# Flamingo layer: probabilities turned by transposing transfers, VectorE's head list reordered

## The diff under test

TensorE no longer turns the probabilities. ScalarE writes the high half of each query tile (`pq_hi`, 128x1601 float16, padded to 1664) as soon as the exponential is there, GpSimd subtracts the low half of the first tile, VectorE that of the second, and SyncE issues four transposing transfers for a head, from SBUF to SBUF, into `pt_hi` and `pt_lo`, which are now held twice. The scores go through four banks, and the product with the context has one start wait for a head. The lists of steps are new; VectorE's begins with the second tile's low half. The last head's product with the context runs inside the next batch's key norms, the tokens of a batch are normalised and transposed one batch ahead instead of all at the start, and GpSimd splits one weight chunk between two of its subtractions. In the diff, `S` and `N` are score chunks, `D` the product with the context, `V` the output product, `T` a scaled chunk, `M` a bias, `L` the low half, `R` the denominators, `O` the output's halves, `A` the addition to the tokens.

```diff
-    PE_STEPS = "C0 S4 V C1 D0 C2 S5 S6 D1 C3 D2 C4 S7 D3 C5 D4 N0 N1 C6 D5 N2 D6 N3"
-    ACT_STEPS = "H0 H1 H2 X0 H3 H4 H5 H6 X1 O"
-    DVE_STEPS = "L0 M0 A L1 T4 L2 T5 T6 L3 L4 T7 M1 L5 N0 L6 N1 N2 N3 O"
-    PE_END = "C0 V C1 D0 G0 C2 D1 G1 C3 D2 G2 C4 D3 G3 C5 D4 G4 C6 D5 G5 D6 G6"
-    ACT_END = "H0 H1 G0 H2 G1 H3 G2 H4 G3 H5 G4 H6 G5 O G6"
-    DVE_END = "L0 A L1 G0 L2 G1 L3 G2 L4 G3 L5 G4 L6 G5 O G6"
-    PE_LAST = "C0 V C1 D0 P0 C2 D1 P1 C3 D2 P2 C4 D3 C5 D4 P3 C6 D5 D6"
-    ACT_LAST = "H0 H1 P0 H2 P1 H3 P2 H4 H5 P3 H6 O"
-    DVE_LAST = "L0 A L1 P0 L2 P1 L3 P2 L4 L5 P3 L6 O"
+    PE_STEPS = "S4 S5 S6 V S7 D0 D1 D2 N0 D3 D4 D5 N1 D6 D7 D8 N2 D9 D10 D11 N3 D12"
+    DVE_STEPS = "L T0 R T1 T2 T3 M0 O T4 T5 A T6 T7 M1"
+    PE_LAST = "V P0 P1 P2 P3 Q"
+    ACT_LAST = "P0 P1 P2 P3 Q"
+    DVE_LAST = "L R O A P0 P1 P2 P3 Q"
+    PE_END = "V G0 G1 G2 G3 G4 G5 G6"
+    ACT_END = "G0 G1 G2 G3 G4 G5 G6"
+    DVE_END = "L R O A G0 G1 G2 G3 G4 G5 G6"
...
+        O_PS = [bank[6][:, u * SQ:(u + 1) * SQ] for u in range(2)]
...
+            def transposes(b, h, u):
+                n = b * H + h
+                sp.wait_ge(s_pv, n + 1)
+                for q in range(QT):
+                    sp.wait_ge(s_hi, 2 * n + q + 1)
+                    sp.sem_inc(paced_sp, 1)
+                    sp.dma_start_transpose(pt_hi[:, u, q, :, :], pq_hi[q][:, :]).then_inc(pt_ld[u][q], 16)
+                    sp.wait_ge(s_lo1 if q else s_lo0, n + (3 if q else 1))
+                    sp.sem_inc(paced_sp, 1)
+                    sp.dma_start_transpose(pt_lo[:, u, q, :, :], pq_lo[q][:, :]).then_inc(pt_ld[u][q], 16)
 
...
+                with sp.Fori(0, H // 2 - 1) as j:
                     for u in range(2):
-                        load_rk(b, 2 * j + u, u)
+                        load_rk(b, 2 * j + 2 + u, u)
+                        transposes(b, 2 * j + u, u)
+                for u in range(2):
+                    transposes(b, H - 2 + u, u)
...
+            def p_lo0(n, u):
+                pool.wait_ge(s_hi, 2 * n + 1)
+                pool.sem_inc(paced_pool, 1)
+                pool.tensor_tensor(pq_lo[0][:, 0:KV], SP[u][0][:, :], pq_hi[0][:, 0:KV], ALU.subtract).then_inc(s_lo0, 1)
...
-                def tr(h, u, g):
+                def pv(h, u, t):
                     n = b * H + h
-                    if g == 0:
-                        pe.wait_ge(s_exp, n * 2 + 4)
-                    last = {0: -1, 1: -3, 2: -2}.get(g, g - 3)
-                    pe.wait_ge(s_lo, n * 7 + last + 8)
-                    for s in range(2):
-                        t = 2 * g + s
-                        if t < NKT:
-                            r = KROWS[t]
-                            for q in range(QT):
-                                m = pe.transpose(T_BANK[g % 3][0:r, s * SQ + q * P:s * SQ + (q + 1) * P],
-                                                 SP[u][q][:, t * P:t * P + r], ident[:, :])
-                    m.then_inc(s_tr, 1)
-
-                def pv(h, g):
-                    n = b * H + h
-                    pe.wait_ge(s_lo, n * 7 + g + 8)
-                    if g == 0:
+                    if t == 0:
                         pe.wait_ge(s_ol, n + 1)
                         pe.wait_ge(rq_guess, 2 * b + 2)
-                    for s in range(2):
-                        t = 2 * g + s
-                        if t < NKT:
-                            r = KROWS[t]
-                            m = splits3(pe, O_BANK[:, 0:SQ], (ctx_hi[0:r, t, :], ctx_lo[0:r, t, :]),
-                                        (pt_hi[0:r, g, s, :], pt_lo[0:r, g, s, :]), start=(t == 0), stop=(t == NKT - 1))
-                    m.then_inc(s_pv, 1)
+                        for q in range(QT):
+                            pe.wait_ge(pt_ld[u][q], 16 * (n - u) + 64)
+                        pe.sem_inc(paced_pe, 1)
+                    r = KROWS[t]
+                    m = splits3(pe, O_PS[u].rearrange("p (q c) -> p q c", q=QT), (ctx_hi[0:r, t, :], ctx_lo[0:r, t, :]),
+                                (pt_hi[0:r, u, :, t, :], pt_lo[0:r, u, :, t, :]), start=(t == 0), stop=(t == NKT - 1))
+                    if t == NKT - 1:
+                        m.then_inc(s_pv, 1)
 
                 def vo(h):
                     n = b * H + h
...
+                def last_pv():
+                    for t in range(NKT):
+                        pv(H - 1, 1, t)
...
-                def p_hi(h, g):
+                def p_hi(h, u, q):
                     n = b * H + h
-                    act.wait_ge(s_pv, n * NG + g + 1)
-                    act.wait_ge(s_tr, n * NG + g + 1)
-                    for r, w in group_parts(g):
-                        m = act.activation(pt_hi[0:r, g, w, :], T_BANK[g % 3][0:r, :].rearrange(
-                            "p (s q) -> p s q", s=2)[:, w, :], ACT.Copy)
...
+                    act.wait_ge(pt_ld[1 - u][q], 16 * (n + u) + 32)
+                    act.wait_ge(s_exp, 2 * n + q + 3)
+                    act.activation(pq_hi[q][:, 0:KV], SP[u][q][:, :], ACT.Copy).then_inc(s_hi, 1)
+
+                def ot_hi_of(h, u):
+                    n = b * H + h
+                    act.wait_ge(s_pv, n + 3)
+                    act.wait_ge(s_vo, n + 1)
+                    act.activation(ot_hi[:, :], O_PS[u], ACT.Copy, scale=1.0 / P_SCALE).then_inc(s_oh, 1)
+
+                def probabilities(h, u):
+                    for q in range(QT):
+                        exps(h, u, q)
+                        p_hi(h, u, q)
+
+                def head(h, u):
+                    probabilities(h + 1, 1 - u)
+                    ot_hi_of(h, u)
...
+                        if not among_first(h, 2):
+                            dve.wait_ge(s_lo0, n - 1)
+                    if k == 4:
+                        dve.wait_ge(s_lo1, n + 1)
                     dve.wait_ge(s_sc, 8 * n + k + 1)
                     dve.sem_inc(paced_dve, 1)
-                    dve.tensor_tensor_reduce(SP[u][q][:, c0:c0 + cn], S_BANK[SCORE_BANK[k]][:, 0:cn],
+                    dve.tensor_tensor_reduce(SP[u][q][:, c0:c0 + cn], S_BANK[k % 4][:, 0:cn],
...
-                def p_rest(h, g):
+                def p_lo1(h, u):
                     n = b * H + h
-                    dve.wait_ge(s_hi, n * NG + g + 1)
-                    for r, w in group_parts(g):
-                        m = dve.tensor_tensor(pt_lo[0:r, g, w, :], T_BANK[g % 3][0:r, :].rearrange(
-                            "p (s q) -> p s q", s=2)[:, w, :], pt_hi[0:r, g, w, :], ALU.subtract)
-                    m.then_inc(s_lo, 1)
+                    dve.wait_ge(s_hi, 2 * n + 2)
+                    dve.tensor_tensor(pq_lo[1][:, 0:KV], SP[u][1][:, :], pq_hi[1][:, 0:KV], ALU.subtract).then_inc(s_lo1, 1)
...
-                def head(h, u, more=True, add=True, steps=DVE_STEPS):
+                def head(h, u, add=True, steps=DVE_STEPS):
                     for step in steps.split():
                         kind, i = step[0], int(step[1:] or 0)
                         if kind == "T":
                             scaled(h + 1, 1 - u, i)
-                        elif kind == "N" and more:
-                            scaled(h + 2, u, i)
                         elif kind == "M":
                             bias(h + 1, i)
                         elif kind == "L":
-                            p_rest(h, i)
-                        elif kind == "O":
-                            ot_rest(h, u)
+                            p_lo1(h, u)
+                        elif kind == "R" and add:
+                            denominators(h - 1, 1 - u)
+                        elif kind == "O" and add:
+                            ot_rest(h - 1, 1 - u)
                         elif kind == "A" and add:
...
-                    scaled(1, 1, k)
+                if not last:
+                    dve.wait_ge(xt_ps, b + 1)
+                    tokens_norm(b + 1)
...
```

More of the change, by code:

```diff
@@ L134, in flamingo_layer @@
         rs_rows = sb("rs_rows", [HG, SQ], F32)
+        rq = sb("rq", [P, QT, H], F32)
+        nrq = sb("nrq", [P, QT, H], F32)
+        mx4 = sb("mx4", [P, QT, 4], F32)
+        mx = sb("mx", [P, QT], F32)
+        nbias = sb("nbias", [P, QT], F32)
+        psum_p = sb("psum_p", [P, 2, QT], F32)
+        rden = sb("rden", [P, QT], F32)
         att = ExitStack()
@@ L425, in _ @@
             pool.memset(upto[:, :, :], 1.0).then_inc(c_done, 1)
-            n = 10
+            for t in range(QT):
+                pool.memset(pq_hi[t][:, KV:KPAD], 0.0).then_inc(c_done, 1)
+                pool.memset(pq_lo[t][:, KV:KPAD], 0.0).then_inc(c_done, 1)
+            n = 10 + 2 * QT
             pool.wait_ge(c_done, n)
@@ L436, in _ @@
                                    ).then_inc(w_split, 1)
[L439 to L467, removed]
@@ L470, in _, with load_weights @@
-            with pool.Fori(0, B) as b:
+            assert KT * F2 % CHUNK == 0 and CHUNK % DM == 0 and CHUNKS % 2 == 0 and 2 * CHUNKS <= H and E == B
```

(97 more changed lines are left out.)

166 lines of the change are left out of this document (77 added, 89 removed).

## The computation

```python
def _L0_xattn_ref(hidden_states, encoder_hidden_states, Wq, Wk, Wv, Wo, gq, gk):
    ...
    q = (hidden_states @ Wq).reshape(B, Sq, H, D)
    k = (encoder_hidden_states @ Wk).reshape(B, Skv, H, D)
    v = (encoder_hidden_states @ Wv).reshape(B, Skv, H, D)
    q = rmsnorm(q, gq)
    k = rmsnorm(k, gk)
    scores = jnp.einsum('bqhd,bkhd->bhqk', q, k) * scale
    attn = jax.nn.softmax(scores, axis=-1)
    out = jnp.einsum('bhqk,bkhd->bqhd', attn, v)
    out = out.reshape(B, Sq, H * D)
    return out @ Wo
...
x = x + jnp.tanh(g_xattn[0]) * _L0_xattn_ref(_layernorm(x, axis=-1), ctx_1024, ...)
x = x + jnp.tanh(g_ffn[0]) * _L0_ffn_ref(_layernorm(x, axis=-1), ...)
```

## Where the time went without the edit

| | |
|---|---|
| time, median of 3 (lowest, highest) | 2493.39 us (2493.02, 2494.09) |
| profiled execution: time, span | 2493.76 us, 2492.2 us |
| TensorE busy | 2328.5 us, 93% |
| VectorE busy | 1912.6 us, 77% |
| ScalarE busy | 1475.9 us, 59% |
| GpSimd busy | 324.0 us, 13% |
| transfers | 180.29 MB, mean 72 GB/s |
| chain that ended last, by engine | PE 78%, ACT 8%, issue 7%, DVE 5% |

### One profiled run, no edit

The page is one execution under the profiler, slowest core; times in us unless marked ns, Lnnn a source line. Parts: engine busy times, 40 slices in busy tenths (PEclk is TensorE's granted clock), DMA queues, the critical chain, the costliest instruction groups (busy, mean ns, idle before and its releaser), DMA issues.

```text
span 2492.2 us, 59203 instructions
## 1 busy us (share of the span) xinstructions
PE 2328.5 (93%) x16437; PEld 1592.9 (64%) x16437; DVE 1912.6 (77%) x5246; ACT 1475.9 (59%) x2608; POOL 324.0 (13%) x590
## 2 busy tenths in 40 slices
PE   4999999999999999999999999999999998999897
PEld 3467755776477756776477756776577756776564
DVE  6778886888788887888788877888688788886433
ACT  3755575556655575556655675557655674555332
POOL 2130003100230013100220013000220012300202
PEclk6999999999999999999999999999999999999998
DMA  5041103210131103210131104210221002324212
GB/s 197 24 132 70 53 1 102 89 61 27 43 117 66 53 1 111 87 66 14 60 113 66 40 1 133 79 65 1 82 104 57 36 24 99 126 90 170 101 56 79
DMA packets 61463, 180.29 MB, mean 72 GB/s; under 512 B 6912, under 2 KB 34704, under 8 KB 60176
## 3 DMA queue, kind: packets, MB, share of 16 engines
q1 hardware_dynamic: 51152, 146.01, 16.6%
q0 software_dynamic: 10176, 32.51, 4.0%
HBM read 153.30 MB, written 25.20 MB: 72 GB/s over the span
## 4 chain that ended last, share of the span: by engine, by line
PE 78%; ACT 8%; issue 7%; DVE 5%; ACTq 1%; DMA 1%; SPq 0%; DVEq 0%
PE bank L281 21%; PE bank L282 19%; PE bank L283 19%; PE bank L692 15%; ACT sp L974 5%; PE bank L620 2%; DVE pt_lo L1283 1%; ACT pt_hi L982 1%; PE bank L646 1%; DVE sp L1258 1%; DMA qp_lo<-in_L_xattn_Wo_dram 1%; DVE ht_lo L1451 1%; PE bank L813 0%; DVE xn L1128 0%; PE bank L557 0%
## 5 line engine op out<-in xcount | busy, mean ns | idle before, releaser
L982 ACT ACTIVATE pt_hi<-bank 128x512 f16<-128x512 f32 (+1 forms) x896 | 505.6, 564 | 633.4 <-PE bank L692 633.0
L1283 DVE TENSOR_TENSOR pt_lo<-bank,pt_hi 128x512 f16<-128x512 f32 (+1 forms) x896 | 580.3, 648 | 171.8 <-ACT pt_hi L982 171.1
L1258 DVE CUSTOM_DVE_ANT_0 sp<-bank,rk_bcast 128x400 f32<-128x400 f32 (+1 forms) x1024 | 563.2, 569 | 37.1 <-PE bank L283 34.8
L692 PE MATMUL bank<-ident,sp 128*128 128x128 f32 (+1 forms) x3328 | 516.4, 275 | 42.2 <-ACT sp L974 42.2
L281 PE MATMUL bank<-pt_hi,ctx_hi 128*128 128x256 f16 (+1 forms) x1664 | 455.5, 274 | 29.2 <-DVE pt_lo L1283 21.9
L974 ACT ACTIVATE sp<-sp,nbias,rq 128x1601 f32<-128x1601 f32 x256 | 438.7, 1714 | 51.6 <-DVE nbias L1276 51.6
L692 PEld LDWEIGHTS bank<-ident,sp 128*128 128x128 f32 (+1 forms) x3328 | 388.2, 141 | 111.7 <-issue 89.1
L283 PE MATMUL bank<-pt_hi,ctx_lo 128*128 128x256 f16 (+1 forms) x1664 | 453.3, 272 | 0.0
L282 PE MATMUL bank<-pt_lo,ctx_hi 128*128 128x256 f16 (+1 forms) x1664 | 453.1, 272 | 0.0
L281 PE MATMUL bank<-ctxt_hi,qp_hi 128*128 128x400 f16 (+1 forms) x1024 | 343.6, 336 | 12.0 <-DVE mx L1258 6.1
L283 PE MATMUL bank<-ctxt_hi,qp_lo 128*128 128x400 f16 (+1 forms) x1024 | 341.7, 334 | 0.0
(11 more groups left out here) (223 smaller groups left out, 3138.1 us busy)
## 6 DMA issues: line engine op xcount, KB each, us to landing
rk_bcast<-keys_inverse_norms SPq DMA_DIRECT2D x128, 800.5 KB, 4.2
split_weights<-xn POOLq DMA_DIRECT2D x54, 256.0 KB, 2.5
w<-split_weights SPq DMA_DIRECT2D x8, 1536.0 KB, 16.1
xn<-_L_ffn_gate_up_proj_dram POOLq DMA_DIRECT2D x32, 256.0 KB, 2.9
ctx_f<-in_ctx_dram SPq DMA_DIRECT2D x8, 768.0 KB
xn<-in_L_ffn_down_proj_dram POOLq DMA_DIRECT2D x16, 256.0 KB, 3.2
sorted_tokens<-zeros SPq DMA_DIRECT2D x23, 128.0 KB, 2.1
xs_in<-sorted_tokens SPq DMA_DIRECT2D x23, 128.0 KB, 2.0
```

The costliest lines, as they stand in the source:

```text
L692: m = pe.transpose(T_BANK[g % 3][0:r, s * SQ + q * P:s * SQ + (q + 1) * P], SP[u][q][:, t * P:t * P + r], ident[:, :])
L982: m = act.activation(pt_hi[0:r, g, w, :], T_BANK[g % 3][0:r, :].rearrange("p (s q) -> p s q", s=2)[:, w, :], ACT.Copy)
L1258: dve.tensor_tensor_reduce(SP[u][q][:, c0:c0 + cn], S_BANK[SCORE_BANK[k]][:, 0:cn], RK[u][:, c0:c0 + cn], 1.0, NEG, ALU.mult, ALU.max, mx4 ...
L1283: m = dve.tensor_tensor(pt_lo[0:r, g, w, :], T_BANK[g % 3][0:r, :].rearrange("p (s q) -> p s q", s=2)[:, w, :], pt_hi[0:r, g, w, :], ALU.s ...
```

## Expected

VectorE's in-order list was taken to bind: 12.5 us per head against 12.7, saving about 24 us over eight batches, plus a guessed 10 us before the loop, giving 2460 us, range 2400 to 2670 (chance of faster 0.54).

## Measured

The kernel now needs 4.6% more time.

| | before | after |
|---|---|---|
| time, median (lowest, highest) | 2493.2 us (2492.87, 2494.09) | 2608.53 us (2605.29, 2611.04) |
| ratio to before, 95% interval | | 1.0461, 1.0443 to 1.0479 |
| granted TensorE clock, mean | 0.984 | 0.916 |

The page of the kernel after: busy shares, granted clock and transfer share in 40 slices, three groups (busy us, mean ns, idle before), three DMA issues (us to landing).

The account below looks back on a forecast made before the run.

Parts of the forecast that it names:

- The new wait in VectorE's list: Head loop: low half waits for exponential 1.7 us, accumulator read, equally long copy and hand-offs, about 3.8 us unfilled.
- the whole list: VectorE's in-order list per head: wait 3.8, chunks 4.0, low half 1.7, addition 0.9, rest 2.1; sum 12.5 us.
- About 3 us per batch of 16 heads, 24 us over eight batches: Head loop: relief left after the new wait, taken as saved time in all eight batches.
- The sum of one undisturbed head: Head loop: VectorE's list put at 12.5 us per head against 12.7 before.
- The rival, transfers: Head loop: four transposes one after another at 3.5 us make a head 14 us, kernel 2650 us; slower overall 0.38.
- the broadcast's rate: Head loop: 800.5 KB in 4.2 us; at it four transposes (1664 KB) and the broadcast need 13 us per head.
- The guess: Before the loop: normalising and transposing only the first batch's tokens there saves 10 us more.

## Looking back

### Why the prediction was wrong

The prediction said 2460 us, faster; the kernel took 2608.5 us, 4.6% slower. The main cause: the four transposing transfers of a head fill the transfer engines (share 0.92 in undisturbed heads, 0.24 when each transposes one of its thirteen blocks), and in the first heads of a batch the weight chunks (load, split, store) come on top of them. Over the 2nd to 6th intervals of a batch (from one head's first exponential to the next head's) the share is then 1.01: the engines are busy for all of the 14.2 us that a head takes there. With all weight traffic taken out of the heads the kernel took 2525.0 us, 83.5 of the 115 us lost; with most of it moved to the key phase, where the transfers idle, and the router's weights loaded earlier, 2535.4 us.

- **The new wait in VectorE's list: right, in size too.** VectorE's next list opens with the low half, which waits for ScalarE's exponential and copy. That wait was put at 3.8 us and is 3.56 (late heads), the whole list at 12.5 us and is 12.46. Filling it with two scaled score chunks (the low half moved behind them) gained 46 us once the weights were in the key phase and the inverse norms' broadcast was issued behind the transposes (2523.5 to 2477.2 us), and nothing measurable before that (2600.8 against 2608.5, intervals overlapping).
- **"About 3 us per batch of 16 heads, 24 us over eight batches" is the step that failed.** The sum of one undisturbed head, 12.5 us against 12.7, was taken for all heads of a batch. The 7th to 14th intervals did not get longer (12.7 us against 12.7). The 2nd to 6th took 14.2 us against 12.8, 54 us in all (1.35 x 5 x 8), and fall back to 12.8 without the weights. In them transposes land late, ScalarE waits for its buffer, TensorE for the turned probabilities (5.02 us in one head) and then runs at half clock (0.50 granted), and GpSimd's subtraction holds up VectorE's low half. The last two are not what counts while the transfers are full: with matmuls added only to keep TensorE busy the clock there rose from 0.88 to 0.95 and the intervals took 14.5 us, and without GpSimd's arithmetic they took 14.2. The profile before showed the weight work (GpSimd's groups and issues), but its meeting with the new transfers had no term in the sum.
- **The rival, transfers, was priced about right, but came true by another way.** At the broadcast's rate a head needs 13 us of transfers, said the prediction, and 14 if the transposes run one after another, which makes 2650 us; the engines were busy 11.5 us (0.92 of 12.5). That is under the list's 12.5 us, so in undisturbed heads they cost nothing while VectorE's list waits, but they left no room for the weights, which the rival did not name either; that its time came near the measured one is in part luck. That list and transfers hide one another is shown: with each transfer cut to one of its thirteen blocks the kernel took 2575.6 us, with VectorE's low half moved behind two scaled score chunks 2600.8, with both 2388.1. The late heads took 12.9, 12.8 and 11.3 us. Why they stay at 12.8 and not at 11.5 with the full transfers is not separated: with the weights moved and the broadcast behind the transposes they took 12.0, and with TensorE kept busy besides (clock 1.00) 11.6.
- **The first interval of a batch was forgotten.** The kernel before scaled four chunks of the second head ahead, and its first interval (from the first head's exponential to the second's) is 8.8 us; it is 12.5 after, since the first head's low half stands before them: 30 us in all (3.7 x 8). With the low half moved behind the first tile's four chunks and bias it was 6.6 us, so the list's order sets it; the later heads of that kernel lost far more (2861.9 us in all). The 15th interval lost 9 us more (13.7 us against 12.5, 1.2 x 8); with the broadcast issued behind the transposes it was 12.3.
- **The end of a batch.** The last head's product with the context moved into the key phase, where TensorE and VectorE were both full before; that phase's evictions, from first to last, take 37.9 to 39.2 us in place of 33.7. The stretch before it is 2.5 to 4.3 us shorter and the query phase 1 to 2 us longer; together 21.8 us over seven batches, of which 10 went with the weight traffic. The windows of the key phase, before and after (length, then busy us of TensorE, its weight loads, VectorE, ScalarE and GpSimd; granted clock, transfer share, GB/s):

```profile
1165.00:1200.00 35.00, 34.36 (x163) 15.80 (x160) 34.31 (x56) 31.37 (x53) 0.00 (x0) 1.00 0.00 0
```

```profile
1206.00:1246.00 40.00, 40.00 (x209) 20.66 (x208) 34.42 (x55) 31.59 (x54) 0.00 (x0) 0.97 0.00 0
```

TensorE is busy throughout in both (after, VectorE is not), with 209 matmuls in 40 us after (39 of them the product moved here) for 163 in 35 us before; VectorE and ScalarE do the same work in both.
- **Setup and tail.** The guess was 10 us for normalising and transposing only the first batch's tokens before the loop; the setup gave them (130.1 to 119.8 us). The tail took it back: 236.2 to 250.1 us, and came down to 241.5 us in the run that moved the weight chunks and loaded the router's weights before the last heads (in the change that load stands behind the last transposes in SyncE's queue); with the weight traffic alone taken away it stayed at 250.0. The other 5 us are not explained.

Still open: what TensorE's lower clock (0.916 for 0.984) costs in the changed kernel itself. With 20 matmuls per head added there only to keep it busy the clock rose to 0.961 and the kernel took 2587.8 us, about 21 us less, but the times spread from 2572 to 2603 us and the profiled execution shows no shorter heads.

### What to carry to other kernels

When work moves from an engine to the transfers, add up the transfers of each stretch, with everything that already runs there, as one would for an engine; a mean share of 21% before (33% in the early heads) says nothing of a stretch that then reaches 100%. Two limits that lie on each other hide one another: an experiment that removes one and finds nothing has not acquitted it until both were removed together. An in-order list should put into a wait only what is ready by then: two chunks fitted and, once the transfers had room, gained 46 us; four chunks and a bias closed a longer loop and cost 250 us.

### What the runs showed of the hardware

Transposing from SBUF to SBUF took much more of the engines per byte than the other transfers. The share was 0.92 with whole transposes and 0.24 with one block of thirteen: 0.68 of 12.5 us, 8.5 us, for twelve thirteenths of four times 426 KB, 1.57 MB, is 185 GB/s, an estimate. With one block, mostly the broadcast was left, and it moved 76 GB/s at the share of 0.24, that is 317 GB/s at a full share. Of the kernel's 929760 packets 875264 are under 512 bytes. The Trainium skill, Advanced Engine Details and Errata, X-Bar Transpose (TRN2), expects 350 to 400 GB/s per core for such transposes; here the measurement is about half of that.

VectorE's low half, which reads two tiles in SBUF, was held while a subtraction of GpSimd that had begun before it ran on: that ended at 1027.79 us, 1.00 us after the low half began, and the low half took 0.85 us longer. Where the low half began first it was GpSimd that was held: the low half kept its 1.83 us, and the subtraction took 2.76 us in place of 1.16.

```profile
750.87 1.83 DVE L1325 TENSOR_TENSOR pq_lo<-sp,pq_hi 128x1601 f16<-128x1601 f32 x1 [3.56 <-ACT pq_hi L1012]
750.95 2.76 POOL L481 TENSOR_TENSOR w<-w_f,w 128x512 f16<-128x512 f32 x1
```

The scaled chunks, which read one bank and one tile in SBUF, were not lengthened (0.57 us beside GpSimd's work and without it). The Trainium skill, SBUF — State Buffer, Who interferes with whom, says that an instruction of VectorE with two inputs in SBUF contends with one of GpSimd that reads SBUF, since its second input comes through a read port that the two share; the trace agrees, with 0.85 us lost to 1.00 us beside it.

Matmuls that compute nothing paid: 14 per head, on the kernel with the weights moved, the broadcast behind the transposes and the low half after two chunks, took it from 2477.2 to 2429.3 us, with the mean granted clock from 0.918 to 0.965. After TensorE had waited 5.02 us its granted clock was 0.50, the lower of its two levels (1.2 and 2.4 GHz), and its 256-column matmuls took 0.42 us and not 0.27.
